# Last attention of an eight-stage model: float32 scores on 32-row strips in place of three-part bf16 scores through DRAM

### What is the reference?

```python
h = rmsnorm(x, ln1_w)
q = (h @ Wq + bq).reshape(batch, seq, NQ, HD)      # 16 heads of 8
k = (h @ Wk + bk).reshape(batch, seq, NKV, HD)
v = (h @ Wv + bv).reshape(batch, seq, NKV, HD)
q = rmsnorm(apply_rope(q, cos, sin), qn_w)
k = rmsnorm(apply_rope(k, cos, sin), kn_w)
k = jnp.repeat(k, rep, axis=2)
v = jnp.repeat(v, rep, axis=2)
scores = jnp.einsum('bthd,bshd->bhts', q, k) / np.sqrt(HD)
scores = jnp.where(causal[None, None], scores, -jnp.inf)
attn = jax.nn.softmax(scores, axis=-1)
out = jnp.einsum('bhts,bshd->bthd', attn, v)
```

### What was edited?

The three parts, the split stage and both DRAM round trips are gone; queries, keys and scores stay float32. Keys and queries keep the layout in which a head is 8 rows. A group now takes one head out of each 32-row strip of the 128: a copy of the queries (VectorE) and a copy of the keys (ScalarE) have the other rows set to zero, and one of the free rows holds ones in the keys and minus the maximum in the queries. Each strip's head is a matmul over 32 rows. The mask of the row scores is added in the same VectorE instruction that takes the maximum; that of the key scores becomes a minimum with zero on the 32 partly masked columns of the exponentials. Key scores, and exponentials, come in pairs of heads. The value projection is done inside the attention stage, after the first group's row scores. Row scores run one group ahead instead of two.

```diff
-def own_split_stage(c, name, units, rest):
+OWN_PLACES = [(1, 0), (1, GRP), (0, 0)]
+OWN_UNITS = [(i, h, lo) for i, lo in OWN_PLACES for h in range(HG)]
+ORU = len(OWN_UNITS)
+MAX_ROWS = [8 * ((g + 1) % NGROUPS) for g in range(NGROUPS)]
...
+def own_attention_stage(c, name, q_t, k_t, src_t, w, q_own, k_own, v_all, tiles, weights, sums_t, max_rows, junk):
...
+        def slots(rows, turn, project, key, keep, values, copy, finish):
+
+            for u in range(ORU):
+                rows(0, u)
+            project()
+            turn(0)
+            for g in range(NGROUPS):
+                for j in range(NTB):
+                    key(g, j, 0)
+                    if g + 1 < NGROUPS and 2 * j < ORU:
+                        rows(g + 1, 2 * j)
+                        rows(g + 1, 2 * j + 1)
+                    key(g, j, 1)
+                    if g + 1 < NGROUPS and j == NTB - 1:
+                        turn(g + 1)
+                    if j:
+                        keep(g, j - 1)
+                        values(g, j - 1)
+                keep(g, NTB - 1)
+                values(g, NTB - 1)
+                copy(g)
+                finish(g)
...
+                for h in range(HG):
+                    row = TILE * h + MAX_ROWS[g]
+                    dst = q_own[g][row:row + 1, :].rearrange("p (r t) -> p r t", t=P)
+                    sp.dma_start(dst, max_rows[g % 2][OT * h:OT * (h + 1), :]).then_inc(s_rows[g % 2], 16)
...
-                    pe.wait_ge(loaded[g], LOADS_OWN)
+                    pe.wait_ge(s_q, g + 1)
...
-                bank = c.bank(ROW_BANK + n % 2)
-                ins = nc.tensor.matmul(bank, q_bufs[g][0:PROD_ROWS, h * OWN + i * P:h * OWN + (i + 1) * P],
-                                       k_bufs[g][0:PROD_ROWS, h * SEQ + lo:h * SEQ + lo + GRP], start=True, stop=True)
-                if lo == i * OWN_SPAN:
-                    ins = nc.tensor.matmul(bank, c.ident_bf, mask, start=False, stop=True, skip_group_check=True)
-                ins.then_inc(s_rs, 1)
+                nc.tensor.matmul(c.bank(ROW_BANK + n % 2), strip(q_own[g], h)[:, i * P:(i + 1) * P], strip(k_t, h)[:, lo:lo + GRP],
+                                 start=True, stop=True).then_inc(s_rs, 1)
+
+            def project():
+                for half in range(2):
+                    bank = c.bank(V_BANK + half)
+                    nc.tensor.matmul(bank, c.ident[0:1, 0:1].to_broadcast([1, P]), w["bv"].unsqueeze(1).to_broadcast([1, TG, P]),
+                                     start=True, stop=False, skip_group_check=True)
+                    for t in range(TG):
+                        at = (half * TG + t) * P
+                        ins = nc.tensor.matmul(bank[:, t * P:(t + 1) * P], src_t[:, at:at + P], w["wv"], start=False, stop=True, skip_group_check=True)
+                    ins.then_inc(s_vp, 1)
 
...
+                nc.tensor.transpose(c.bank(TURN_BANK)[0:N, OWN:OWN + P], nm[g % 2], c.ident[:]).then_inc(s_mt, 1)
...
+            def key(g, j, pair):
+                n, w_ = unit(g, j, pair), width(j)
+                if j == 0 and pair == 0:
+                    pe.wait_ge(s_k, g + 1)
+                    pe.wait_ge(s_rows[g % 2], 16 * HG * (g // 2 + 1))
+                if n == 1:
+                    pe.wait_ge(s_vc, NTB)
                 if n >= 2:
                     pe.wait_ge(s_exp, n - 1)
-                for h in range(HG):
-                    bank = c.bank(2 * (n % 2) + h // 2)[:, h % 2 * OWN:h % 2 * OWN + w]
-                    nc.tensor.matmul(bank, k_bufs[g][0:ROWS, h * SEQ + j * P:h * SEQ + (j + 1) * P],
-                                     q_bufs[g][0:ROWS, h * OWN + OWN - w:(h + 1) * OWN], start=True, stop=True)
-                    ins = nc.tensor.matmul(bank[:, 0:OWN_ROWS], mask[0:OWN_ROWS, 0:P], c.ident_bf[0:OWN_ROWS, 0:OWN_ROWS],
-                                           start=False, stop=True, skip_group_check=True)
+                for m in range(2):
+                    h = 2 * pair + m
+                    ins = nc.tensor.matmul(c.bank(2 * (n % 2) + m)[:, 0:w_], strip(k_own[g], h)[:, j * P:(j + 1) * P],
+                                           strip(q_own[g], h)[:, OWN - w_:OWN], start=True, stop=True)
                 ins.then_inc(s_ks, 1)
 
             def values(g, j):
-                n, w = NTB * g + j, width(j)
-                pe.wait_ge(s_exp, n + 1)
+                n, w_ = NTB * g + j, width(j)
...
+            def own_keys(g):
+                nc.scalar.activation(k_own[g], k_t, ACT.Identity, scale=c.const["group_mask"][:, g:g + 1],
+                                     bias=c.const["group_one"][:, g:g + 1]).then_inc(s_k, 1)
+
+            def project():
+                for j in range(NTB):
+                    act.wait_ge(s_vp, j // TG + 1)
+                    src = c.bank(V_BANK + j // TG)[:, j % TG * P:(j % TG + 1) * P].rearrange("p (h g v) -> p g h v", g=NGROUPS, h=HG)
+                    nc.scalar.activation(v_all[:, :, j, :, 0:HD_], src, ACT.Copy).then_inc(s_vc, 1)
...
+            def key(g, j, pair):
+                n, w_ = unit(g, j, pair), width(j)
                 act.wait_ge(s_ks, n + 1)
-                if n >= 3:
-                    act.wait_ge(s_pv, n - 2)
-                banks = c.psum[:, 2 * (n % 2):2 * (n % 2) + 2, :].rearrange("p a b -> p (a b)").rearrange("p (h t) -> p h t", h=HG)
-                nc.scalar.activation(weights[n % 3][:, :, 0:w], banks[:, :, 0:w], ACT.Exp, scale=SCORE_SCALE).then_inc(s_exp, 1)
+                if n >= 6:
+                    act.wait_ge(s_pv, n // 2 - 2)
+                first = 2 * (n % 2)
+                nc.scalar.activation(weights[n // 2 % 3][:, 2 * pair:2 * pair + 2, 0:w_], c.psum[:, first:first + 2, 0:w_], ACT.Exp,
...
+                    own_keys(g + 2)
...
+                low, dst, scores = low_max[g % 2][:, h:h + 1], nm[g % 2][:, h * OT + i:h * OT + i + 1], c.bank(ROW_BANK + n % 2)
...
-                dst = nm[g % 2][:, h, i:i + 1] if lo == 0 else hi[g % 2][:, h:h + 1]
-                nc.vector.tensor_reduce(dst, c.bank(ROW_BANK + n % 2), AX.X, ALU.max, negate=True).then_inc(s_max, 1)
...
+                if (i, lo) == (1, 0):
+                    nc.vector.tensor_reduce(low, scores, AX.X, ALU.max, negate=True).then_inc(s_max, 1)
+                    return
+                if n >= 4:
+                    dve.wait_ge(s_max, n - 3)
+                nc.vector.tensor_tensor_reduce(junk[:, n % 2, :], scores, mask, -1.0, low if lo else 3.0e38, ALU.add, ALU.min, dst).then_inc(s_max, 1)
+
+            def keep(g, j):
+                n = NTB * g + j
+                part = weights[n % 3][:, :, 0:OWN_ROWS]
+                dve.wait_ge(s_exp, 2 * n + 2)
+                nc.vector.tensor_tensor(part, part, kept_keys.unsqueeze(1).to_broadcast([P, HG, OWN_ROWS]), ALU.min).then_inc(s_kept, 1)
...
+            for g in range(NGROUPS):
+                nc.vector.tensor_scalar(q_own[g], q_t, c.const["group_mask"][:, g:g + 1], None, ALU.mult).then_inc(s_q, 1)
...
-    own_split_stage(c, "split7", units, [cv.take(src.shape[1]) for src, *_ in units])
...
-    token_major_stage(c, "v7", c.ht, P, w["wv"], lambda t: [(ACT.Copy, v_all[:, :, t, :, 0:HD_], 0, P, HEADS)], bias=w["bv"], load=store_and_load)
+    k_own = [c.regions[0][:, g * SEQ:(g + 1) * SEQ] for g in range(NGROUPS)]
+    q_own = [cv.take(OWN) for _ in range(NGROUPS)]
...
+        ("group_mask", q % 32 // HD_ == np.arange(NGROUPS)[None, :]), ("group_one", q % 32 == np.array(MAX_ROWS)[None, :]),
...
+        ("keep", np.where(at[:, None] <= np.arange(OWN_ROWS)[None, :] * SHARE + share, MOST, 0.0)),
```

More of the change, by code:

```diff
@@ L819, in _ @@
                     n += 1
[L822 to L853, removed]
 def output_stage(c, name, src, src_t, w, dst, gate=None, bias=None, load=None):
@@ L1048 @@
 SCORE_SCALE = 1.0 / float(np.sqrt(8.0))
[L1051 to L1066, removed]
 def store_half(eng, dram, part, half, src):
@@ L1522 @@
 OWN_SPAN = SHARE * P
-OWN_UNITS = [(i, h, lo) for h in range(HG) for i in reversed(range(OT)) for lo in range(0, (i + 1) * OWN_SPAN, GRP)]
-ORU = len(OWN_UNITS)
 def own_stage(c, name, chosen, normed, own_t, gain, copies, v_all):
@@ L1561, in _ @@
                 nc.scalar.activation(flat(dst), c.bank(1 + k)[:, 0:OWN], ACT.Copy).then_inc(s_copy, 1)
[L1564 to L1568, removed]
-def own_split_stage(c, name, units, rest):
-    nc = c.nc
[L1574 to L1601, removed]
@@ L1604 @@
-LOADS_OWN = 16 * (2 * PARTS + 1)
-def own_attention_stage(c, name, loaded, q_bufs, k_bufs, v_all, tiles, weights, sums_t, small_bf, mask, load):
-    nc = c.nc
-    ROW_BANK, OUT_BANK, TURN_BANK = 4, 6, 7
+OWN_PLACES = [(1, 0), (1, GRP), (0, 0)]
[3 more added lines that the diff above has]
+def own_attention_stage(c, name, q_t, k_t, src_t, w, q_own, k_own, v_all, tiles, weights, sums_t, max_rows, junk):
+    nc = c.nc
+    ROW_BANK, OUT_BANK, TURN_BANK, V_BANK, TILE = 4, 6, 7, 2, P // HG
@@ L1613, in own_attention_stage @@
     N = HG * OT
```

(144 more changed lines are left out.)

### Where does the old version spend its time?

The page is one execution under the profiler, slowest core; times in us unless marked ns, Lnnn a source line. Parts: engine busy times, 40 slices in busy tenths (PEclk is TensorE's granted clock), DMA queues, the critical chain, the costliest instruction groups (busy, mean ns, idle before and its releaser), DMA issues. The chain is left out here.

```text
span 1422.0 us, 15220 instructions; the slowest of 8 cores (1411.8 to 1422.0 us)
## 1 busy us (share of the span) xinstructions
PE 1080.7 (76%) x4950; PEld 545.6 (38%) x4955; DVE 834.3 (59%) x2047; ACT 488.3 (34%) x702; POOL 321.6 (23%) x217
## 2 busy tenths in 40 slices
PE   4845577677668789778549996999459997579988
PEld 2212223225255636545112334767212433233347
DVE  4899888994775527346548954222457882444204
ACT  3734232332102242333114674333313666111232
POOL 0168497980005405301400000000200000100000
PEclk9878799997678779788668997999756999555557
DMA  2457375644000000012530100000630100050000
GB/s 72 111 133 177 89 221 163 221 163 146 1 9 24 1 0 0 1 42 70 169 75 1 36 2 8 1 0 1 207 85 1 35 2 4 1 111 1 1 1 5
DMA packets 27789, 85.10 MB, mean 60 GB/s; under 512 B 6206, under 2 KB 12222, under 8 KB 26654
## 3 DMA queue, kind: packets, MB, share of 16 engines
q1 hardware_dynamic: 27710, 84.12, 20.8%
HBM read 77.54 MB, written 4.52 MB: 58 GB/s over the span
## 5 line engine op out<-in xcount | busy, mean ns | idle before, releaser
L662 DVE TENSOR_TENSOR_SCAN scratch<-psum,scratch 128x1024 f32<-128x1024 f32 x64 | 145.0, 2281 | 3.0 <-POOL scratch L583 2.0
L1448 ACT ACTIVATE scratch<-psum 128x1024 f32<-128x1024 f32 (+1 forms) x96 | 88.4, 953 | 125.6 <-PE psum L1405 80.6
L528 ACT ACTIVATE psum<-weights,small 128x1024 f32<-128x1024 f32 x64 | 71.5, 1118 | 164.1 <-DVE scratch L662 164.0
L405 PE MATMUL psum<-products,constants 128*128 128x512 f32 x176 | 97.3, 685 | 20.1 <-DVE products L670 20.1
L2309 DVE SCALAR_TENSOR_TENSOR x_stream<-psum,expert_weights,x_stream 128x128 f32<-128x128 f32 x192 | 54.1, 344 | 98.1 <-PE psum L2221 86.5
L2221 PEld LDWEIGHTS psum<-weights,scratch 128*128 128x128 f32 x832 | 102.1, 196 | 20.8 <-issue 14.1
L2221 PE MATMUL psum<-weights,scratch 128*128 128x128 f32 x832 | 106.2, 282 | 1.6 <-DVE expert_weights L2142 0.5
L1474 DVE TENSOR_REDUCE small<-psum 128x1 f32<-128x512 f32 x128 | 84.8, 686 | 19.6 <-PE psum L1384 18.6
L1384 PE MATMUL psum<-weights 72*128 72x512 bf16 (+3 forms) x192 | 65.9, 398 | 33.3 <-DMA weights<-q_parts 29.2
L1480 DVE CUSTOM_DVE_ANT_0 scratch<-psum,scratch,small 128x512 bf16<-128x512 f32 (+3 forms) x128 | 67.2, 545 | 34.8 <-PE psum L1384 33.8
L2266 ACT ACTIVATE scratch<-psum,weights 128x512 f32<-128x512 f32 x80 | 55.0, 687 | 88.1 <-PE psum L2206 88.1
(11 more groups left out here) (378 smaller groups left out, 2040.0 us busy)
## 6 DMA issues: line engine op xcount, KB each, us to landing
normed<-bc_rows SPq DMA_DIRECT2D x43, 512.0 KB, 5.1
normed_again<-bc_rows SPq DMA_DIRECT2D x31, 512.0 KB, 5.2
normed_t<-bc_rows SPq DMA_DIRECT2D x10, 512.0 KB, 6.9
weights<-in_retention SPq DMA_DIRECT2D x1, 5068.5 KB, 17.7
weights<-in_gated_layer SPq DMA_DIRECT2D x1, 5036.5 KB, 18.0
weights<-in_wide_experts SPq DMA_DIRECT2D x1, 4193.0 KB, 15.9
k_parts<-scratch SPq DMA_DIRECT2D x18, 128.0 KB, 2.5
weights<-k_parts SPq DMA_DIRECT2D x24, 96.0 KB
```

The costliest lines, as they stand in the source:

```text
L405: ins = nc.tensor.matmul(c.bank(SUM_BANK + g), c.ident, read[:, dve_before(m) % 2, g * GRP:(g + 1) * GRP], start=False, stop=m % NSTATE == ...
L528: nc.scalar.activation(decay[m % 2], delta[b][:, k, :], ACT.Exp, scale=neg_a[:, k, n:n + 1]).then_inc(s_dec, 1)
L662: nc.vector.tensor_tensor_scan(state[:, m % DEPTH, :], decay[m % 2], inp[:, m % DEPTH, :], 0.0, ALU.mult, ALU.add).then_inc(s_st, 1)
L1448: nc.scalar.activation(room_of(n, t)[:, 2 * pair:2 * pair + 2, 0:w], c.psum[:, first:first + 2, 0:w], ACT.Exp, scale=SCORE_SCALE).then_inc ...
```

### How fast was the old version?

| what | value |
|---|---|
| time, median of 3 runs | 1430.0 us (1424.63 to 1431.51) |
| span of the profiled execution, slowest core | 1422.0 us (cores 1411.8 to 1422.0) |
| TensorE busy over the span | 1080.7 us (76%) |
| VectorE busy | 834.3 us (59%) |
| ScalarE busy | 488.3 us (34%) |
| row scores L1670, matmuls with a 72-row operand, 512 columns | 48, mean 617 ns |
| their mask L1673 / maxima on VectorE L1746 | mean 632 ns / 690 ns |
| key scores L1692, from 1285.1 us on / their mask L1694 | 128, 38.5 us / 128, 26.0 us |
| exponentials on ScalarE, L1727 | 32, 20.8 us |

### What did the forecast say?

TensorE was taken to bound the stage. Loops of about 92 us plus the work ahead made some 117 us of 133, a gain of 16; with a third of 35 us for a faster clock, 1402 us, range 1370 to 1432.

### What happened to the run time?

The edit cost 0.63% of the run time.

The changed kernel is slower by 0.6%: 1434.42 us median (1428.98 to 1476.54, 20 runs) against 1425.91 us (1417.01 to 1434.08, 20 runs) for the kernel before; the ratio is 1.0063, 95% interval 1.0043 to 1.0082. All ratios here leave out runs such as the one of 1476.54 us, in which the cores of one die showed a lower clock and a longer time. The forecast was 1402 us.

What follows compares the result with a forecast made beforehand.

Steps and rivals of the forecast that it cites:

- Ahead of the loops: Before the loops: one group's row scores 12 to 15 us, projection 6 plus 3 for bias, turned maxima 3.
- TensorE bounds the loops: In the attention loops: TensorE, busy 19.4 of 20 us at granted clock 0.50 before the change, bounds this stage.
- Row scores at 10 us a group: In each loop with row scores: 6 x 1.74 = 10 us for a group, two strips running together.
- 8 and 3.5: Key scores of a group: 1152 columns twice, 8 us, and 3.5 us fixed.
- Strips that alternate give back some 5 us a loop: In each loop: strips alternating between key and row scores may give back some 5 us.
- the 29 us forecast: One loop with row scores: row scores 10, keys 8 and 3.5 fixed, values 6, turning 1, together 29 us.
- A third of 35 us for a faster clock: In the loops: dense float32 may raise the clock, up to 35 us more gain; about a third was taken.
- The last loop: The fourth loop of the attention, without row scores, put at 18 us.
- three loops of 24 and a last of 18: The four attention loops together: about 92 us, as before the change.
- one strong way to the other side: Strips do not overlap, row scores cost 21 and keys 19 us a group, kernel near 1500 us; slower by over 0.5%: 0.13.

Runs made afterwards that it cites:

- both bf16 kernels: The changed kernel with single bf16 copies of queries and keys: in its own order, ratio 0.9787; with the minimum ahead of the row maxima, 0.9644.

### Why was the prediction wrong?

The forecast was a gain of 28 us, from 1430 to 1402 us; the kernel became 0.6% slower (ratio 1.0063, interval 1.0043 to 1.0082). **The cause of the loss is in the loops: they took 115.5 us instead of 90.9, while TensorE was busy 87.9 us against 87.4. The added time is idle time, and most of it, 19.9 us, is TensorE waiting, ahead of the value sums, for the minimum that zeroes masked exponentials, which VectorE's program places behind two row maxima.** With that minimum issued ahead of the maxima, and nothing else changed, the stretch from the start of the attention to its end fell from 143.3 to 128.6 us and the kernel was level with the one before (0.9989, interval 0.9943 to 1.0034). What keeps that kernel from a large gain is the array time of float32 scores at the low clock: with single bf16 copies in their place, which are less exact, the stretch fell by another 47.7 us and the kernel reached 0.9644 (0.9575 to 0.9713). Either cost alone is larger than the 10.6 us by which the stretch grew.

Point by point, as terms of the stretch, which the forecast put at 133 - 28 = 105 us and which took 143.3:

- **Ahead of the loops: nearly right.** The split, the round trip and one group of row scores leave; 24 to 27 us were forecast for what is left, 27.8 were measured, against 41.8 before.
- **TensorE bounds the loops: this is the step that failed.** It was read off the kernel before, 19.4 us busy in 20 at granted clock 0.50, and carried over to a loop whose dependencies had changed. Before, a key mask was a matmul in TensorE's own order, and value sums needed only the exponentials; after, they need VectorE, and there an instruction waits its turn behind maxima that wait for float32 row scores. The sum priced a loop with row scores as TensorE's work alone, 24 us, and put no wait on another engine in it. In the changed kernel such a loop has TensorE busy 24.8 us, close to that, and idle 8.6, so 33.4 us. With the minimum issued first it took 28.5, so the order cost 4.9 us a loop, 14.7 in all. The Trainium skill's page "TensorE: Matmul & The Clock Gate" gives, in its table of specifications, VectorE's queue as "8 strict FIFO" and only TensorE's as one that reorders in part; the trace agrees, VectorE idle 3.82 us ahead of a maximum, 3.4 of them with the minimum's data ready.
- **Row scores at 10 us a group: mis-sized.** With the minimum first, a loop took 28.5 us against the 24 forecast, 13.5 us over three loops. There the row scores keep TensorE busy 13.9 us of a loop, 3.9 more than priced: two float32 matmuls of 512 columns side by side take 2.08 us where they start together, against 1.74 priced, and longer in steps where the second starts 0.6 us late, after a row maximum. Another 2.5 us of the loop are idle; smaller terms give some 2 back. Key scores took 11.4 us where 8 and 3.5 were priced.
- **Strips that alternate give back some 5 us a loop: right.** Row and key scores are in flight together for 5.0 us of such a loop (3.9 in the changed kernel). That the loop came out near the 29 us forecast without this credit is chance: the dearer row scores and the idle time took it up. The same page of the Trainium skill (Part 3, on row and column tiling) says that matmuls start and end in program order. For the starts this trace does not agree. In a step of the changed kernel the key scores of strips 3 and 4 start at 1280.16, ahead of row scores on strips 1 and 2 that stand before them in the program and start at 1280.94. The exponential of those key scores starts only at 1282.98, just after the row scores end at 1282.85, though the records have the key scores done at 1281.17; that would fit ends in program order.
- **A third of 35 us for a faster clock: nothing came.** The granted clock was 0.50 in every stretch of the profiled core's loops, and in those of the profiled cores of both bf16 kernels, though it was 1.00 in an earlier attention of the kernel before. Only the last microseconds on single cores rose (core 6 of the changed kernel: 0.74 over its last 13 us, and 2.2 us less for the stretch). That is 12 us of the miss. Why this attention keeps the low clock was not tested.
- **The last loop** was put at 18 us and took 15.4, on the good side.

The forecast's sum calls three loops of 24 and a last of 18 "about 92"; they are 90. With that, 14.7 for the order, 13.5 for the rest of the loops, 12 for the clock and 0.8 ahead of the loops, less 2.6, are 38.4 us: the distance between 105 and 143.3. The forecast named one strong way to the other side, strips that do not overlap and a kernel near 1500 us. That is not what happened: they overlap in pairs, and the time ended on the other side for another reason, in the order of VectorE, an engine busy for only 33.8 of the 115.4 us of the loops. Whether row scores two groups ahead, as before, would have hidden part of the wait was not tested.

### What carries over to other kernels?

When a step of a pipeline moves from the engine that bounds a loop to one that is mostly idle, price its place in that engine's queue, not only its length: here a minimum of 0.28 us, 18 times behind row maxima, cost 14.7 us, and one moved line gave it back. Ask of every instruction what the one ahead of it waits for. And a busy share read off the old loop says what bounded the old loop; after a change of dependencies, compare idle time ahead of each group first.

### What did the runs show of the hardware that was not expected?

- TensorE stayed at the lower of its two clocks, 1.2 GHz (granted 0.50), for 91 us in which it was busy 87.4 us, and for 115 us after the change, whether its score matmuls were bf16 on 72 to 75 rows or float32 or bf16 on 32 rows. In an earlier attention of the kernel before, 37.4 us busy in 40 went with a granted clock of 1.00. So the busy share alone, 94% there and 96% here, does not tell the clock:

```profile
1160.00:1200.00 40.00, 37.42 (x313) 15.29 (x312) 12.24 (x56) 26.24 (x37) 0.00 (x0) 1.00 0.01 2
```

- Float32 row scores on two strips took 2.08 us a pair of heads at that clock where single bf16 took 0.60 to 0.64 us a pair, so a bit over three times. A quarter had been expected for bf16; it was 0.3.

```profile
1285.49 1.22 PE L1579 MATMUL psum<-scratch 32*128 32x512 f32 x2
```

This line of the changed kernel is one of the two halves of a float32 pair, run beside key scores of the other two strips (L1611, which start at 1285.48); the kernel with bf16 in the same order shows a whole pair, one instruction for each head:

```profile
1293.51 0.64 PE L1580 MATMUL psum<-scratch 32*128 32x512 bf16 x2
```

- In these records matmuls on free strips start ahead of matmuls that stand before them in the program but whose strips are busy. In this step of the changed kernel the program has key scores of heads on strips 1 and 2, row scores on the same strips, then key scores on strips 3 and 4. All eight key instructions start before the row scores; the second exponential starts only when the row scores have ended. The same holds in every second step with row scores of both float32 kernels, and in most such steps with bf16.

```profile
1280.13 1.04 PE L1611 MATMUL psum<-scratch,weights 32*128 32x192 f32 x8
...
1280.94 1.92 PE L1579 MATMUL psum<-scratch 32*128 32x512 f32 x4
1281.19 0.49 ACT L1655 ACTIVATE scratch<-psum 128x384 f32<-128x384 f32 x1 [1.73 <-PE psum L1611]
...
1282.98 0.49 ACT L1655 ACTIVATE scratch<-psum 128x384 f32<-128x384 f32 x1 [1.30 <-remote]
```
